# Ternary units handed on by one slot and spread over six of every eight slots; constants loaded in three groups

## The diff under test

In the second ternary pass a unit comes in slots 1 to 6 of every eight, from slot 88 on, where before one came in every slot from 83 to 146; the 64 units now end at slot 172. ScalarE scales a unit in its slot, VectorE (dve_unit) and GpSimd take it one slot later, and GpSimd does its layer-norm pieces ahead of the cast in a slot. The later pieces of a tile's layer norm move by one slot, as do the reading of the next group's input on VectorE and one small residual (dve_hs_lo). At the start the 18 constants, loaded on ScalarE's queue and awaited as one, come in three groups: 4 on ScalarE's queue first, 12 on the SP queue after the first five stream loads, and 2 (the scale and shift of the layer norm, 512 KB each) ahead of the loads of W_D. VectorE takes all residuals of the first input and of W_in, of which GpSimd took about half before, and it does so ahead of any wait for constants. The folding steps of TensorE are set among the first eight chunks: chunk 0, then the steps of W_B with chunks 1 to 3 between them, chunks 4 to 7 among the later steps.

```diff
@@ -74,12 +74,15 @@
     k = slot - 16
     if 0 <= k < 2 * NU:
         return "t1", 1 + k // NU, k % NU
-    k -= 2 * NU + 3
-    if 0 <= k < 2 * NU:
+
+    p, m = divmod(slot - T2_SLOT, 8)
+    k = 6 * p + m - 1
+    if p >= 0 and 1 <= m <= 6 and k < 2 * NU:
         return "t2", 1 + k // NU, k % NU
     return None
 
 
+T2_SLOT = 24 + 2 * NU
 FIN_SLOT = 16 + 2 * NU
 
 
@@ -125,7 +128,8 @@
     return 2 * (NAG - 1) + v // 9 if v >= 0 and v % 9 == 0 and v // 9 < 3 else None
 
 
-LAST_SLOT = 24 * NAG + 28
+LAST_SLOT = 24 * NAG + 30
+
 
 def build_nc():
     nc = bass.Bass("TRN2", target_bir_lowering=False)
...
@@ -389,9 +395,25 @@
         sp.dma_start(out=(w1q_hbm, w2q_hbm)[w - 1][r0:r0 + 128, c0:c0 + 1024],
                      in_=tb[k % 4][:]).then_inc(tb_st[k % 4], 16)
 
+    def sp_consts_mid(sp):
+        for dst, src in ((s_idf, id_f32), (s_hsel, hsel), (s_qmask, qmask), (bbc, b_B_cols),
+                         (bgate, b_gate), (s_boutc, b_out_cols), (hsA[0], hs_init),
+                         (hsA[1], hs_init), (s_convw, convw), (s_convb, convb)):
+            sp.dma_start(out=dst[:], in_=src[:]).then_inc(c_mid, 16)
+        sp.dma_start(out=xtm[0:81, :], in_=C_ext[:]).then_inc(c_mid, 16)
+        sp.dma_start(out=CA[0:1, 0:AWM], in_=hs_init[1:2, :]).then_inc(c_mid, 16)
+
+    def sp_consts_late(sp):
+        sp.dma_start(out=s_gamb[:], in_=gamma_b[:]).then_inc(c_late, 16)
+        sp.dma_start(out=s_betb[:], in_=beta_b[:]).then_inc(c_late, 16)
+
     def sp_stage_b(sp):
         lag = RS + 2
         for n in range(len(STREAM) + lag):
+            if n == RS:
+                sp_consts_mid(sp)
+            if n == PLACE["w", 1, 0]:
+                sp_consts_late(sp)
             if n < len(STREAM):
                 kind, a, b = STREAM[n]
                 if n >= RS:
@@ -480,6 +502,7 @@
             tr = pe.transpose(ps_g[0][:, c * S:(c + 1) * S], t_s[0:S, c * 128:(c + 1) * 128],
                               s_idf[0:S, 0:S])
         tr.then_inc(gt_tr, 1)
+        pe_chunk(pe, 5)
         pe.wait_ge(g_fill, 3)
         for c in range(8):
             pe.matmul(ps_g[1][0:GM, 0:1], ab[:, c * GM:(c + 1) * GM], s_binc[:, c:c + 1],
@@ -496,6 +519,8 @@
                                buf("it", 0, c)[:, nh * 512:(nh + 1) * 512],
                                start=(c == 0), stop=(c == 7))
             mm.then_inc(freed("it", 0, c), 1)
+            if c in (2, 5):
+                pe_chunk(pe, 6 + c // 3)
         pe.wait_ge(wgt_ev, 1)
         for c in range(8):
             o = (c // 4) * 512 + (c % 4) * GM
@@ -573,12 +598,15 @@
         mm.then_inc(attn_mm, 1)
 
     def pe_stage_b(pe):
-        pe.wait_ge(const_ld, 16 * NCONST)
-        for slot in range(8):
-            pe_chunk(pe, slot)
-            pe_fold_b(pe, slot)
-        mm = pe.nop()
-        mm.then_inc(gt_mm, 1)
+        pe_chunk(pe, 0)
+        pe.wait_ge(c_early, 16 * NEARLY)
+        for c in range(8):
+            pe_fold_b(pe, c)
+            if c in (1, 3, 5):
+                pe_chunk(pe, (c + 1) // 2)
+        pe.nop().then_inc(gt_mm, 1)
+        pe_chunk(pe, 4)
+        pe.wait_ge(c_mid, 16 * NMID)
         pe_fold_rest(pe)
         pe_gates(pe, "xo", 0)
         for i in range(NPRE):
@@ -720,12 +748,14 @@
         v.memset(dqcols[:], 0.0).then_inc(setup_v, 1)
         v.memset(s_mhalf[:], -0.5).then_inc(setup_v, 1)
         v.memset(ab[:, 0:8 * GM], 0.0).then_inc(setup_v, 1)
-        v.wait_ge(const_ld, 16 * NCONST)
+        for h in range(2):
+            dve_lo_stream(v, "xo", 0, h)
+        for c in range(8):
+            dve_lo_weight(v, 0, c)
+        v.wait_ge(c_mid, 16 * NMID)
         v.tensor_scalar(s_qm127[:], s_qmask[:], 127.0, None, OP.mult).then_inc(setup_v, 1)
         v.wait_ge(setup_v, 5)
-        dve_lo_stream(v, "xo", 0, 0)
-        for c in range(0, 8, 2):
-            dve_lo_weight(v, 0, c)
+        v.wait_ge(c_early, 16 * NEARLY)
         v.wait_ge(ca_hi, 3)
         v.tensor_sub(CA[64:81, :], xtm[64:81, :], t_s[64:81, :].bitcast(BF16)[:, 0:H]
                      ).then_inc(ca_hi, 1)
@@ -734,15 +764,18 @@
                       ).then_inc(g_fill, 1)
         v.tensor_copy(Gv[:, :, 64:80], wfgt[:].rearrange("p (c t) -> p c t", c=8)
                       ).then_inc(g_fill, 1)
-        for slot in range(8):
+        for slot in range(5):
             dve_slot(v, slot)
         v.wait_ge(gt_tr, 1)
         v.tensor_copy(Gv[:, :, 0:16], ps_g[0][:, 0:8 * S].rearrange("p (c t) -> p c t", c=8)
                       ).then_inc(g_fill, 1)
+        dve_slot(v, 5)
         v.wait_ge(bias_mm, 1)
         v.tensor_add(bG[:], ps_g[1][0:GM, 0:1], bgate[:]).then_inc(bias_v, 1)
         v.wait_ge(bias_v, 1)
         v.tensor_add(bG[0:S, :], bG[0:S, :], ps_g[1][0:S, 1:2]).then_inc(bias_v, 1)
+        for slot in (6, 7):
+            dve_slot(v, slot)
         v.wait_ge(wg_hi, 1)
         v.wait_ge(bias_v, 2)
         v.tensor_sub(WG_lo[:].rearrange("p (c t) -> p c t", c=2),
@@ -813,17 +846,17 @@
             v.wait_ge(lad_v, b + 7)
             v.bn_aggr(mv[1][0:e, :], bst[1][0:e, :].rearrange("p (c s) -> p c s", c=2)
                       ).then_inc(lad_v, 1)
-        t = tile_piece(slot, 6)
+        t = tile_piece(slot, 7)
         if t is not None:
             e = tile_rows(t)
             v.wait_ge(lad_a, LA * t + 1)
             v.tensor_reduce(lc[0:e, 6:7], ab[0:e, :], AX, OP.max).then_inc(lad_v, 1)
-        t = tile_piece(slot, 7)
+        t = tile_piece(slot, 8)
         if t is not None:
             e = tile_rows(t)
             v.wait_ge(lad_g, LG * t + 9)
             v.reciprocal(lc[0:e, 9:10], lc[0:e, 8:9]).then_inc(lad_v, 1)
-        t = tile_piece(slot, 8)
+        t = tile_piece(slot, 9)
         if t is not None:
             e = tile_rows(t)
             v.wait_ge(lad_g, LG * t + 12)
@@ -832,19 +865,9 @@
             v.tensor_scalar(q_i[0:e, :], t_s[0:e, :], mv[1][0:e, 0:1], lc[0:e, 11:12],
                             OP.subtract, OP.mult).then_inc(lad_v, 1)
 
-    def dve_beside(v, slot):
-
-        g, r = divmod(slot, 24)
-        if r in (10, 12) and g + 1 < NAG:
-            dve_lo_stream(v, "xo", g + 1, (r - 10) // 2)
-        if 8 <= slot < 16:
-            dve_lo_weight(v, 2, slot - 8)
-        if r == 22 and g + 1 < NAG:
-            dve_u(v, "xo", g + 1)
-            dve_scan(v, "xo", g + 1)
-        if r == 23 and g + 1 < NAG:
-            dve_hs_lo(v, g + 1)
-        u = tern_at(slot)
+    def dve_unit(v, slot):
+
+        u = tern_at(slot - 1)
         if u and u[0] == "t2":
             k = (u[1] - 1) * NU + u[2]
             v.wait_ge(t2_sc, k + 1)
@@ -852,6 +875,19 @@
                 v.wait_ge(t2_cast, k - 1)
             v.tensor_scalar(tk[k % 2][:], buf(*u)[:, 0:1024], 1.49, -1.49, OP.min, OP.max
                             ).then_inc(freed(*u), 1)
+
+    def dve_beside(v, slot):
+
+        g, r = divmod(slot, 24)
+        if r in (11, 13) and g + 1 < NAG:
+            dve_lo_stream(v, "xo", g + 1, (r - 11) // 2)
+        if 8 <= slot < 16:
+            dve_lo_weight(v, 2, slot - 8)
+        if r == 22 and g + 1 < NAG:
+            dve_u(v, "xo", g + 1)
+            dve_scan(v, "xo", g + 1)
+        if r == 0 and 1 <= g < NAG:
+            dve_hs_lo(v, g)
         if slot == FIN_SLOT:
             for i in range(2 * NU - RS, 2 * NU):
                 wait_used(v, "t1", 1 + i // NU, i % NU)
@@ -881,13 +917,12 @@
                 v.wait_ge(tr_pe, 2 * (g - 1))
             v.tensor_scalar(zS[g % 2][:, s_], od, s_binc[:, m:m + 1], None, OP.add
                             ).then_inc(xp_ev, 1)
-            if m < 7:
-                dve_beside(v, slot)
+            dve_unit(v, slot)
             v.wait_ge(xp_hi, c + 1)
             v.tensor_sub(pB_l[:, s_], zS[g % 2][:, s_], pB_h[:, s_]).then_inc(xp_lo, 1)
-            if m == 7:
-                dve_beside(v, slot)
+            dve_beside(v, slot)
         elif ph == 1:
+            dve_unit(v, slot)
             if m < 7:
                 dve_beside(v, slot)
             v.wait_ge(y_hi, c + 1)
@@ -900,10 +935,12 @@
             v.wait_ge(xp_ev, 8 * (g + 1))
             v.scalar_tensor_tensor(zS[g % 2][:, s_], od, s_boutc[:, m:m + 1],
                                    zS[g % 2][:, s_], OP.add, OP.add).then_inc(z_ev, 1)
+            dve_unit(v, slot)
             dve_beside(v, slot)
 
     def dve_stage_b(v):
         dve_start(v)
+        v.wait_ge(c_late, 16 * NLATE)
         for slot in range(8, LAST_SLOT):
             dve_slot(v, slot)
         v.wait_ge(r1q_st, 16 * NT)
@@ -1080,29 +1117,25 @@
         a.dma_start(out=xtm[0:e, :], in_=x_tm[t * 128:t * 128 + e, :]).then_inc(xtm_ld, 16)
 
     def act_start(a):
-        for dst, src in ((bmt, B_cols), (s_binc, b_in_cols), (s_idf, id_f32), (bbc, b_B_cols),
-                         (wigt, ig_cols), (wfgt, fg_cols), (bgate, b_gate), (s_hsel, hsel),
-                         (s_qmask, qmask), (s_boutc, b_out_cols), (hsA[0], hs_init),
```

(35 more changed lines are left out.)

## The program it belongs to

```python
xp = x @ W_in + b_in
Bx = (xp @ W_B + b_B) @ B_mat
ig, fg = sigmoid(xp @ W_ig + b_ig), sigmoid(xp @ W_fg + b_fg)
h_t = fg_t * h_(t-1) + ig_t * Bx_t                    # scan over the 4096 positions
y = tanh(hs @ C_mat + (xp @ W_D + b_D)) @ W_out + b_out + xp
x = layernorm(x + layernorm(y) * gamma + beta)

act_quant(a)    = clip(round(a * s), -128, 127) / s,  s = 127 / max|a| per row
weight_quant(w) = clip(round(w * s), -1, 1) / s,      s = 1 / mean|w|
h = act_quant(x) @ weight_quant(w1).T
h = silu(conv1d_depthwise(h, conv_w, width 3) + conv_b)
x = layernorm(x + act_quant(h) @ weight_quant(w2).T)
```

## The kernel as it stood

| what | value |
|---|---|
| time, median of 3 runs | 1405.67 us (1369.1 to 1445.97) |
| the profiled execution's own time | 1366.29 us |
| its span on the slowest core (cores: 1353.8 to 1364.7 us) | 1364.7 us |
| TensorE busy, of the span | 1119.1 us (82%) |
| VectorE busy | 854.8 us (63%) |
| ScalarE busy | 737.0 us (54%) |
| GpSimd busy | 236.8 us (17%) |
| mean DMA rate | 125 GB/s |
| chain that ended last, by engine | TensorE 49%, VectorE 15%, issue 14%, ScalarE 11%, DMA 5% |

### One profiled run, no edit

How to read it: one execution, slowest core, us unless ns; L and a number is a source line. 1 busy time by engine, 2 the same in 40 slices (tenths; PEclk the granted TensorE clock), 3 DMA queues, 4 the chain that set the end, 5 groups by cost and what they waited for, 6 DMA issues and landing times.

```text
span 1364.7 us, 25866 instructions; the slowest of 8 cores (1353.8 to 1364.7 us)
## 1 busy us (share of the span) xinstructions
PE 1119.1 (82%) x8427; PEld 841.9 (62%) x8427; DVE 854.8 (63%) x1548; ACT 737.0 (54%) x1171; POOL 236.8 (17%) x397
## 2 busy tenths in 40 slices
PE   0987799999987786899996036588898989898977
PEld 0446588888876675798885025455565656565633
DVE  2215636363655645656453529898988989898940
ACT  2216647575643553634131228686867768686841
POOL 2105001111233434532112200000000000000011
PEclk9989799999989887899998569899999989898989
DMA  6557777877686785751011165110122120201012
GB/s 200 163 176 238 213 215 232 247 235 244 192 227 186 204 235 156 244 194 58 25 55 41 45 165 156 48 29 1 63 43 59 32 65 26 72 18 48 17 62 78
DMA packets 88127, 170.80 MB, mean 125 GB/s; under 512 B 33581, under 2 KB 51681, under 8 KB 87994
## 3 DMA queue, kind: packets, MB, share of 16 engines
q1 hardware_dynamic: 78738, 146.06, 37.1%
q10 hardware_dynamic: 9256, 23.09, 4.8%
HBM read 133.17 MB, written 29.65 MB: 119 GB/s over the span
## 4 chain that ended last, share of the span: by engine, by line
PE 49%; DVE 15%; issue 14%; ACT 11%; DMA 5%; POOL 3%; ACTq 1%; SPq 1%; DVEq 1%; POOLq 0%
PE ps_a L563 11%; PE ps_a L564 10%; PE ps_a L565 10%; PE ps_o L610 6%; PE ps_m L629 5%; DVE hpre L939 3%; ACT sc_a L1220 2%; DMA o_t<-r_hbm 2%; ACT hq_b L1242 2%; DVE sc_a L920 2%; DVE hq_i L966 1%; DVE sc_a L928 1%; ACT hact L1231 1%; PE ps_tr L472 1%; PE ps_tr L494 1%
## 5 line engine op out<-in xcount | busy, mean ns | idle before, releaser
L629 PE MATMUL ps_m<-r1qg,w1q 128*128 128x258 bf16 x2048 | 260.7, 283 | 40.7 <-DVE hpre L939 26.3
L629 PEld LDWEIGHTS ps_m<-r1qg,w1q 128*128 128x128 fp8e4 x2048 | 205.0, 101 | 99.2 <-issue 48.2
L610 PE MATMUL ps_o<-w2q,hq_b 128*128 128x512 fp8e4 x1024 | 241.6, 384 | 1.6 <-ACT hq_b L1242 1.6
L1220 ACT ACTIVATE sc_a<-hpre,s_convb,s_cw 128x256 f32<-128x256 f32 x256 | 138.8, 589 | 97.2 <-DVE hpre L939 96.8
L563 PE MATMUL ps_a<-pB_h,WD_hi 128*128 128x256 bf16 (+1 forms) x512 | 143.6, 280 | 38.0 <-DVE pB_l L887 26.6
L563 PE MATMUL ps_a<-X_hi,Win_hi 128*128 128x256 bf16 (+1 forms) x512 | 140.2, 274 | 34.1 <-DVE Win_lo L676 29.1
L610 PEld LDWEIGHTS ps_o<-w2q,hq_b 128*128 128x128 bf16 x1024 | 101.6, 99 | 105.6 <-issue 7.8
L563 PE MATMUL ps_a<-X_hi,Wout_hi 128*128 128x256 bf16 (+1 forms) x512 | 142.8, 279 | 18.6 <-DVE X_lo L894 17.1
L564 PE MATMUL ps_a<-pB_l,WD_hi 128*128 128x256 bf16 (+1 forms) x512 | 144.1, 281 | 0.0
L565 PE MATMUL ps_a<-pB_h,WD_lo 128*128 128x256 bf16 (+1 forms) x512 | 143.6, 281 | 0.0
L564 PE MATMUL ps_a<-X_lo,Wout_hi 128*128 128x256 bf16 (+1 forms) x512 | 143.0, 279 | 0.0
(11 more groups left out here) (143 smaller groups left out, 1936.6 us busy)
## 6 DMA issues: line engine op xcount, KB each, us to landing
stream<-w1t_f SPq DMA_DIRECT2D x64, 512.0 KB, 6.0
stream<-w2t_f SPq DMA_DIRECT2D x64, 512.0 KB, 5.3
stream<-xo_fm SPq DMA_DIRECT2D x16, 520.0 KB, 4.7
stream<-xq_fm SPq DMA_DIRECT2D x16, 520.0 KB, 5.0
xtm<-x_tm ACTq DMA_DIRECT2D x16, 512.0 KB
r_hbm<-ab ACTq DMA_DIRECT2D x16, 512.0 KB
o_t<-r_hbm SPq DMA_DIRECT2D x16, 512.0 KB, 4.3
out_tm<-o_t SPq DMA_DIRECT2D x16, 512.0 KB, 2.8
```

The costliest lines, as they stand in the source:

```text
L610: mm = pe.matmul(ps_o[:, nh * 512:(nh + 1) * 512], hq_b[g % 2][:, c * GW + si * 128:c * GW + si * 128 + 128], w2q[:, c * H + nh * 512:c * ...
L629: mm = pe.matmul(ps_m1[n % 2][:, i * 512:i * 512 + HW], w1q[:, c * DH + m * 128:c * DH + m * 128 + 128], r1qg[L % 2][:, c * RQW + 1:c * RQ ...
L1220: a.activation(sc_a[n % 2][:, i * GW:(i + 1) * GW], hpre[n % 2][:, i * HW + 1:i * HW + 1 + GW], AF.Identity, bias=s_convb[:, m:m + 1], sca ...
```

## A guess before measuring

Late constants at the start and VectorE's wait for ScalarE's scaling in the second ternary pass were taken to bind. 1366 us less 58 (12 start, 46 pass) gives about 1308; predicted 1310 us, range 1284 to 1355.

## On the chip

New time over old: 0.9467, so faster.

The changed kernel took 1294.52 us, median of 4 runs (1294.16 to 1402.26); the kernel before, beside it, 1387.38 us (1365.38 to 1445.97). Some executions, in the experiments too, ran with a die at a lower granted clock and are left out of the ratios and of the times of the first experiment: without them the ratio here is 0.9467, 95% interval 0.9437 to 0.9498, that is 1294.4 us beside 1367.2 us, about 73 us less.

The account below looks back on a forecast made before the run.

Parts of the forecast that it names:

- The main cause: Second ternary pass: VectorE's conversion idles 39.3 us of 150 awaiting ScalarE's same-slot scaling; handing on ends it, 46 us back.
- The start: Kernel start: four early constants, residuals taken as the stream lands and chunks between folding steps gain 12 us net.
- the first chunk: Kernel start: with four early constants and residuals taken as the stream lands, it runs about 10 us earlier.
- folding steps among the chunks: Kernel start: chunks between the folding steps hide their evictions, another 4 us gained.
- the two late constants: Ahead of W_D: they add 1 MB, about 2 us of loss that may show.
- the wait for the constants: Kernel start: TensorE waits for all eighteen, the last landing at 22.7 us, before VectorE frees the first stream buffers.
- The term that was mis-sized: Second ternary pass: phase turns, layer-norm steps and the cast's waits on stores keep some 12 us of 58 lost.
- the bound: Second ternary pass: VectorE's work at TensorE's full rate, six units in eight slots, about 77 us of 107, 72%.
- The way to the other side: Second ternary pass: slots staying at 3.9 us over 85 slots cost 27 us more, 1393 us; slower given 0.05.

Follow-up runs that it names:

- the first experiment: The changed kernel with its units in every slot again (83 to 146), still handed on by one slot: 1300.7 and 1302.4 us.

## Afterwards

### Why the prediction was right, and where it was too small

The forecast was 1310 us (1284 to 1355), 58 us less than the profiled execution before; the kernel takes 1294.5 us, 73 us less.

**The main cause.** The second ternary pass held TensorE up because VectorE converted a unit in the slot in which ScalarE scaled it. Handing the unit on by one slot is what pays: with that alone undone, for VectorE and GpSimd together, the kernel takes 1353.8 us instead of 1294.5, 59 us more; VectorE's wait for the scaling is 71.4 us again instead of 2.0, and TensorE's waits for VectorE's residuals are 39.9 us instead of 1.2. With the units put back into every slot and the hand-over kept it takes 1300.7 and 1302.4 us. So spreading the units over six of eight slots is worth 6 to 8 us once the hand-over is there, and without the hand-over nothing: 1353.8 us with the spread, 1354.0 us without.

**How the wait cost so much.** It was a circle between two engines that work in order: VectorE adds the bias, ScalarE rounds that block and only then scales the unit, VectorE waits for it, converts, takes the residual, and only then comes to the next block's bias. With the circle put back, VectorE stood idle 1.72 us in each of four slots of phase 0 that followed one another, and a slot took 3.13 us without a layer-norm step and 5.12 us with one of 2.06 us, where TensorE needs 2.6. Neither engine was full: in 350 to 600 us VectorE was busy 143 us of 250 before the change, and is busy 169 us now.

**The start was right in place and nearly in size, and only in part for the reason given.** The forecast took 12 us: 10 for the first chunk (TensorE's work of the first slot), 4 for folding steps among the chunks, less 2 for the two late constants ahead of W_D. The traces show 15.3 us: the last of chunk 0's eight pieces is 10.8 us earlier (the forecast read that piece, at 39.73 us, as the beginning of the chunk, which was at 27.88 us), the way from there to the gates is shorter by 4.4 us (59.96 us before, 55.59 us after), and from the gates to chunk 8 it takes 51.4 us before and 51.3 us after, so no cost of the late constants shows. With all constants issued by ScalarE and awaited as one again 8.9 us were lost. The forecast put the late start down to the wait for the constants; it left out that ScalarE issues their loads before it rounds anything, so that in that run its first rounding begins at 17.4 us instead of 6.4. VectorE could then not have taken its first residual before about 18.5 us, an estimate, wait or no wait; it took it at 21.05 us, and takes it at 7.60 us in the changed kernel. Neither the issuing, nor the wait, nor the folding order was run alone; the folding order's part is read from the two traces only.

**The term that was mis-sized.** The forecast let 46 of 58 us come back in the second pass and left 12 us to phase turns, layer-norm steps and the cast's waits for stores. That remainder is near nothing: TensorE waits 1.2 us for VectorE's residuals in 320 to 640 us after the change, and the whole stretch from chunk 8 to the last transposes is 59.0 us shorter, where the forecast had 46. The forecast had the bound that says so, VectorE 72% busy at the full rate (it is 109.72 us of 150, 73%), but then took off an allowance that no row carried. A likely reason why none was needed, argued from the program and not run, is that four buffers between TensorE and VectorE take up the layer-norm steps as long as VectorE catches up between them. With one unit in every slot, VectorE 50 us of 60 busy, they do so nearly: 5.4 us of waits.

**Part of the loss was clock.** Before, TensorE stood idle 42.3 us in 350 to 600 us, but 58 us were lost: the matmuls it did took 207.7 us, where at the 0.109 us of the undisturbed stretch (180 to 330 us) 1757 of them take 192 us, an estimate. The granted clock was 0.89 there on average, between its levels of 1.2 and 2.4 GHz, behind idle gaps of up to 6.4 us, and it is 1.00 now. The forecast counted matmuls in place of waits, and so had the 16 us of clock in its sum. The Trainium skill, "TensorE: Matmul & The Clock Gate", section "What's actually happening", says that "the default state is throttled, and activity releases the throttle"; the two stretches agree, with 0.89 beside 42 us of idle time and 1.00 beside 1.2 us. The same page of the Trainium skill, section "Wait — 56ns, not 53.3ns?", gives a matmul N / 2.4 GHz and about 2.5 ns, by which 256 columns would be 109.2 ns, an estimate; 150 us for 1376 matmuls, nearly all of 256 columns, are 109.0 ns in the undisturbed stretch after the change.

**The way to the other side did not open.** It was that five stream buffers held a slot longer, or the stores, would keep each slot at 3.9 us, and the longer pass would cost 27 us. GpSimd does wait for stores in the changed kernel (28.0 us in 340 to 490 us on those of w1), but it has time for it: VectorE waits 0.5 us for GpSimd's casts in the whole pass, and TensorE does 2275 matmuls in 250 us where the rate of the undisturbed stretch would make 2293.

### What to carry to other kernels

Where two engines that work in order pass a piece of side work within one step of the main work, look whether the producer's part stands behind something that the consumer makes in the same step; if so, let the consumer take it one step later, before thinning the work out. Size such a stretch by the count of main instructions done in it, against the rate of a stretch without gaps, since idle time alone leaves out what the clock loses behind it; and look at the helper engine's busy share at the full rate: here, at 73%, the whole loss came back. At the start of a kernel, ask of each wait on a group of loads which of them the waiter reads first, and of the engine that issues them what work of its own stands behind the issuing.

### What the runs showed of the hardware

One core moved 266 GB/s over 60 us while TensorE ran at 98% of its full rate (538 matmuls beside 550) and all eight cores ran the same program; 245 GB/s, the rate of the busiest stretch read before the change (30 us), was no ceiling.

VectorE's rounding to int16 in the layer norm (128 x 1024, the same instruction each time) took from 0.80 to 2.75 us within the trace before, from 0.81 to 2.75 us within the trace after, and GpSimd's cast of a unit from 1.03 to 2.04 us in the trace after. In that trace a cast of 1.89 us (428.02 us) and a residual of 1.25 us instead of 0.41 us (428.94 us) lie over each other. Whether the one slows the other was not tried.
